# The first FFN as an up pass that shares its time with the weights' quantiser, and a down pass that reads h back from HBM

### What does this kernel compute?

```python
def fp4_quant_dequant(x):            # blocks of 16 along the last dim
    xb = x.reshape(shape[:-1] + (shape[-1] // BLOCK, BLOCK))
    scale = jnp.max(jnp.abs(xb), axis=-1, keepdims=True) / 6.0
    scale = jnp.maximum(scale, jnp.float32(1e-12))
    idx = jnp.searchsorted(_MID, jnp.abs(xb / scale))
    return (_GRID[idx] * jnp.sign(xb / scale) * scale).reshape(shape)

def fp4_linear(x, w):
    return jnp.einsum('bsk,nk->bsn', fp4_quant_dequant(x), fp4_quant_dequant(w))

def ffn(x):                          # w_gate, w_up: 2816 x 1024; w_down: 1024 x 2816
    h = jax.nn.silu(fp4_linear(x, w_gate)) * fp4_linear(x, w_up)
    return fp4_linear(h, w_down)

x = x + 0.5 * ffn(layernorm(x))
x = x + attention(layernorm(x))      # q, k with silu and rotation; sum(q k masked) v; gate; norm; Wo
x = x + 0.5 * ffn(layernorm(x))
```

### What does the change do?

The first FFN becomes two passes. In the up pass the program goes through 101 slots; a slot has at most one chunk of gate and up products (`GU` lists the 96 chunks: first tile by tile for the weight chunks that are there, then chunk by chunk), some pieces of the weights' quantiser (`pieces_by`), and steps of x. The gate and up weights are held as chunks, three of six at a time, and stored to HBM from there; x is kept quantised and transposed for all 16 tiles; h goes to HBM (`s_h`) in f32. In the down pass h is read back, quantised and multiplied by the down weights, with two accumulators. The products that scale x and h by the reciprocal (`block_scale`) stay on VectorE, those of the weights on GpSimd. Attention's weights are loaded by converting DMAs of GpSimd in the down pass, straight into place, and its first three tiles are normalised there. The second FFN's up weights, input and part of the down weights are loaded in attention's last two tiles. The tensors are placed anew for this. The core of the diff:

```diff
-WPIECES = ([("g", r, 0, DM) for r in range(NKI)] + [("u", r, 0, DM) for r in range(NKI)]
+WPIECES = ([(n, r, 0, DM) for m0, mw in CH for n in "gu"
+            for r in range(m0 // TILE, (m0 + mw) // TILE)]
            + [("d", r, c, w) for r in range(DK) for c, w in ((0, 1024), (1024, 1024), (2048, 768))])
+NP = len(WPIECES)
+GU = ([(t, 0) for t in range(4)] + [(t, 1) for t in range(4)]
+      + [(t, c) for t in range(4, NT) for c in (0, 1)]
+      + [(t, c) for c in (2, 3) for t in range(NT)]
+      + [(t, c) for t in range(NT) for c in (4, 5)])
+NGU = len(GU)
+NU = {u: n for n, u in enumerate(GU)}
+LEAD = 4
+SLOTS = LEAD + NGU + 1
+FLUSH = 84
+XSLOT = {-2: 0, -1: 1, 0: 3, 1: 4, 2: 5, 3: 6}
+XSLOT.update({t: 2 * t + 2 for t in range(4, NT)})
...
+HSTEP = {90: (0, "A"), 92: (0, "B"), 94: (1, "A")}
+def pieces_by(s):
+    if s < 3:
+        return 3 * (s + 1)
+    if s < 8:
+        return min(11 + 2 * (s - 3), 19)
+    if s < 36:
+        return 19 + (s - 8) // 4 + 1
+    if s < 68:
+        return 26 + (s - 35) * 29 // 32
+    return min(55 + (s - 67) * 13 // 16, NP)
...
+def grids_by(s):
+    return NP if s >= FLUSH else max(0, pieces_by(s) - 2)
...
+    s_h = nc.dram_tensor("s_h", [NTOK, FFI], F32).ap()
...
+        for s in range(SLOTS):
+            t = XSTEP.get(s, -2)
+            if t >= -1 and t + 5 < NT:
+                y.wait_ge(*at("x_normed0", t + 1))
+                load_x(t + 5)
+            for i in pieces_in(s):
+                if i >= 2 and i + 3 < NP:
+                    y.wait_ge(*at("w_quantised", i - 2))
+                    load_w(i + 3)
+            n = s - LEAD
+            if n in [NU[(0, c)] for c in range(6)]:
+                c = GU[n][1]
+                m0, mw = CH[c]
+                for w in "gu":
+                    y.wait_ge(*at("w_resident", last_piece(c, w)))
+                    landed(y.dma_start(out=s_w[w][:, DK * m0:DK * (m0 + mw)],
+                                       in_=Wc[w][c % 3][:, 0:DK * mw]), f"st_c{w}{c % 3}", c)
+            if n >= 1:
+                t, c = GU[n - 1]
+                m0, mw = CH[c]
+                y.wait_ge(*at("h_made0", n - 1))
+                landed(y.dma_start(out=s_h[rows(t), m0:m0 + mw], in_=hc[(n - 1) % 4][:, 0:mw]),
+                       f"st_h{(n - 1) % 4}", n - 1)
+            if 60 <= s < 64:
+                t = s - 60
+                y.wait_ge(*at("x_normed0", NT - 4 + t))
+                landed(y.dma_start(out=xin0[t][:], in_=dx[rows(t), :]), f"ld_xin0_{t}", NT + t)
+            if FLUSH + 2 <= s < FLUSH + 5:
+                if s == FLUSH + 2:
+                    y.wait_ge(*at("w_quantised", NP - 1))
+                    y.wait_ge(*at("turned0", TURN0[("w", NP - 1)]))
+                load_h(y, s - FLUSH - 2)
...
+    def load_h(y, t):
+        if t == 2:
+            y.wait_ge(*at("gu0", NU[(NT - 1, 3)]))
+            for w in "gu":
+                y.wait_ge(*at(f"st_c{w}0", 3))
+        n = NU[(t, 5)]
+        y.wait_ge(*at(f"st_h{n % 4}", n))
+        y.wait_ge(*at(f"st_h{(n - 1) % 4}", n - 1))
+        landed(y.dma_start(out=hin[t % 3][:], in_=s_h[rows(t), :]), f"ld_hin{t % 3}", t)
+    def down_traffic(y):
+        for k in range(NT + 2):
+            if k + 3 < NT:
+                y.wait_ge(*at("hq_made0", k, "B"))
+                load_h(y, k + 3)
+            t = k - 2
+            if t >= 0:
+                y.wait_ge(*at("x_added0", t))
+                landed(y.dma_start(out=s_x1[rows(t), :], in_=xin0[t % 4][:]),
+                       f"st_x0_{t % 4}", t)
+            if 4 <= k + 1 < NT:
+                y.wait_ge(*at(f"st_x0_{(k - 3) % 4}", k - 3))
+                landed(y.dma_start(out=xin0[(k + 1) % 4][:], in_=dx[rows(k + 1), :]),
+                       f"ld_xin0_{(k + 1) % 4}", NT + k + 1)
...
+        y.wait_ge(*at("st_w"))
         for t in range(NT - 4, NT):
             y.wait_ge(*at(f"st_x0_{t % 4}", t))
-        for t in range(3):
-            landed(y.dma_start(out=xl[t][:], in_=s_x1[rows(t), :]), f"ld_xl{t % 3}", t)
-        for n in "qkvo":
-            y.wait_ge(*at("st_a" + n))
-            landed(y.dma_start(out=aw[n][:].rearrange("p (k c) -> p k c", c=DM),
-                               in_=s_a[n].rearrange("(k p) c -> p k c", p=128)), "ld_a" + n)
-        y.wait_ge(*at("st_w"))
-        landed(y.dma_start(out=Z1["Wg"][:], in_=s_w["g"]), "ld_Wg1")
+        y.wait_ge(*at("down0", NT - 1))
+        landed(y.dma_start(out=z["Wg"][:], in_=s_w["g"]), "ld_Wg1")
...
+            if c == NT - 2:
+                y.wait_ge(*at("P", PUSE[("g1", NG - 1, 0)]))
+                y.wait_ge(*at("x_normed", NT - 1))
+                landed(y.dma_start(out=z["Wu"][:], in_=s_w["u"]), "ld_Wu1")
+                for t in range(3):
+                    y.wait_ge(*at(f"st_xr{t % 2}", t))
+                    landed(y.dma_start(out=z["xin"][t][:], in_=s_x2[rows(t), :]),
+                           f"ld_xin1_{t}", t)
+                landed(y.dma_start(out=z["Wd"][:, 0:DLATE], in_=s_w["d"][:, 0:DLATE]),
+                       "ld_Wd1")
         for c in (NT - 2, NT - 1):
             y.wait_ge(*at("att_added", c))
             landed(y.dma_start(out=s_x2[rows(c), :], in_=xr[c % 2][:]), f"st_xr{c % 2}", c)
-        y.wait_ge(*at("intra", NT - 1, 1))
-        landed(y.dma_start(out=Z1["Wu"][:], in_=s_w["u"]), "ld_Wu1")
         y.wait_ge(*at("wo", NT - 1, 1))
-        landed(y.dma_start(out=Z1["Wd"][:], in_=s_w["d"]), "ld_Wd1")
-        for t in range(3):
-            y.wait_ge(*at(f"st_xr{t % 2}", t))
-            y.wait_ge(*at("att_added", NT - 1))
-            y.wait_ge(*at(f"st_xr{NT % 2}", NT - 2))
-            y.wait_ge(*at(f"st_xr{(NT - 1) % 2}", NT - 1))
-            landed(y.dma_start(out=Z1["xin"][t][:], in_=s_x2[rows(t), :]), f"ld_xin1_{t}", t)
+        landed(y.dma_start(out=z["Wd"][:, DLATE:], in_=s_w["d"][:, DLATE:]), "ld_Wd1")
...
+    def up_tensor(t):
+        for s in range(SLOTS):
+            for i in grids_in(s - 1):
+                t.wait_ge(*at("w_quantised", i))
+                turn0(t, ("w", i), wq[i % 3], 0, WPIECES[i][3] // 128)
+            if XSTEP.get(s - 1, -1) >= 0:
+                i = XSTEP[s - 1]
+                t.wait_ge(*at("xq_made0", i))
+                turn0(t, ("x", i), xq0, 0, 8)
+            n = s - LEAD
+            if 0 <= n < NGU:
+                i, c = GU[n]
+                mw = CH[c][1]
+                if i == 0:
+                    for w in "gu":
+                        t.wait_ge(*at("w_resident", last_piece(c, w)))
+                if c == 0:
+                    t.wait_ge(*at("turned_out0", TURN0[("x", i)]))
+                if n >= 2:
+                    t.wait_ge(*at("h_made0", n - 2))
+                for w, ps, name in (("g", psg, "gate0"), ("u", psu, "gu0")):
+                    for kk in range(DK):
+                        m = t.matmul(ps[n % 2][:, 0:mw], xqT0[i][:, kk * 128:(kk + 1) * 128],
+                                     Wc[w][c % 3][:, kk * mw:(kk + 1) * mw],
+                                     start=(kk == 0), stop=(kk == DK - 1))
+                    done(m, name, n)
+    def down_tensor(t):
+        def h_turn(i):
+            t.wait_ge(*at("hq_made0", i, "A"))
+            turn0(t, ("h", i, 0), hq0, 0, 8)
+            t.wait_ge(*at("hq_made0", i, "B"))
+            turn0(t, ("h", i, 1), hq0, 8, 8)
+            turn0(t, ("h", i, 2), hq0, 16, 6)
+        h_turn(0)
+        for i in range(NT):
+            if i + 1 < NT:
+                h_turn(i + 1)
+            t.wait_ge(*at("turned_out0", TURN0[("h", i, 2)]))
+            if i == 0:
+                t.wait_ge(*at("w_resident", NP - 1))
+                t.wait_ge(*at("h_made0", NGU - 1))
+            if i >= 2:
+                t.wait_ge(*at("x_added0", i - 2))
+            ps = (psd, psd2)[i % 2]
+            for hf in range(2):
+                for kk in range(NKI):
+                    m = t.matmul(ps[:, hf * 512:(hf + 1) * 512],
+                                 hqT0[i % 2][:, kk * 128:(kk + 1) * 128],
+                                 Wd0[:, kk * DM + hf * 512:kk * DM + (hf + 1) * 512],
+                                 start=(kk == 0), stop=(kk == NKI - 1))
+            done(m, "down0", i)
...
+        for s in range(SLOTS):
+            if s in XSTEP:
+                t = XSTEP[s]
+                if t + 2 < NT:
+                    statistics(t + 2)
+                if 0 <= t + 1 < NT:
+                    inverse_x(t + 1)
+                if t >= 0:
+                    grid_x(t)
+            for i in pieces_in(s):
+                w = WPIECES[i][3]
+                v.wait_ge(*at(f"ld_wl{i % 5}", i))
+                if i >= 2:
+                    v.wait_ge(*at("w_scaled", i - 2))
+                block_inverse(v, "w", wl[i % 5][:, 0:w], w // 16, wbm, wsh[i % 3],
+                              wiv[i % 2], i)
+                if i >= 2:
+                    grid_w(i - 2)
+            if s == FLUSH:
+                grid_w(NP - 2)
+                grid_w(NP - 1)
```

(192 more changed lines are left out.)

284 lines of the change are left out of this document (205 added, 79 removed).

### What did one profiled run look like?

How to read it: one execution, slowest core, us unless ns; L and a number is a source line. 1 busy time by engine, 2 the same in 40 slices (tenths; PEclk the granted TensorE clock), 3 DMA queues, 4 the chain that set the end, 5 groups by cost and what they waited for, 6 DMA issues and landing times.

```text
span 1768.4 us, 25908 instructions; the slowest of 8 cores (1758.5 to 1768.4 us)
## 1 busy us (share of the span) xinstructions
PE 1373.9 (78%) x8664; PEld 768.4 (43%) x8800; DVE 1165.4 (66%) x1534; ACT 786.6 (44%) x1013; POOL 295.1 (17%) x349
## 2 busy tenths in 40 slices
PE   1222225999999999956699999941399999999996
PEld 1221212455455545424466666620154545454453
DVE  6998974776767676623577776630467777777763
ACT  4888872434343433313355555430234343444341
POOL 4777760000000000000122221110000000000000
PEclk9999998999999999978799999975699999999998
DMA  5445449723131312019222211218100101010000
GB/s 158 151 143 175 143 110 112 125 78 93 57 114 57 114 57 69 13 64 320 93 73 72 73 61 53 68 37 256 64 25 25 48 25 48 25 40 34 35 14 24
DMA packets 35648, 147.91 MB, mean 84 GB/s; under 512 B 4096, under 2 KB 4352, under 8 KB 34880
## 3 DMA queue, kind: packets, MB, share of 16 engines
q1 hardware_dynamic: 34976, 137.61, 24.0%
q0 software_dynamic: 544, 8.65, 4.3%
HBM read 112.44 MB, written 50.86 MB: 92 GB/s over the span
## 4 chain that ended last, share of the span: by engine, by line
PE 66%; DVE 18%; DMA 5%; issue 5%; ACT 2%; SPq 2%; DVEq 1%; POOL 1%; ACTq 0%; another core or an unknown queue 0%; POOLq 0%
PE psd L365 17%; PE psg L352 17%; PE psu L352 17%; PE psP L434 5%; DVE wbm L897 4%; DVE wq L915 4%; PE psT L325 3%; PE psP L455 3%; DMA xin<-s_x 2%; DVE wsh L900 2%; DMA xl<-s_x 2%; PE psP L548 2%; SPq L268 1%; PE psY L410 1%; DVE qr L1048 1%
## 5 line engine op out<-in xcount | busy, mean ns | idle before, releaser
L352 PE MATMUL psu<-Wu,xqT 128*128 128x512 bf16 x1535 | 336.5, 362 | 0.1
L352 PE MATMUL psg<-Wg,xqT 128*128 128x512 bf16 (+1 forms) x1474 | 328.0, 365 | 6.2 <-ACT xqT L721 3.0
L365 PE MATMUL psd<-Wd,hqT 128*128 128x512 bf16 x1376 | 310.3, 382 | 5.2 <-ACT hqT L731 3.6
L352 PEld LDWEIGHTS psu<-Wu,xqT 128*128 128x128 bf16 x1536 | 150.5, 98 | 155.5 <-issue 2.5
L308 PE MATMUL psT<-ident,wq 128*128 128x128 bf16 x528 | 67.1, 306 | 193.1 <-DVE wq L915 193.1
L365 PEld LDWEIGHTS psd<-Wd,hqT 128*128 128x128 bf16 x1408 | 138.3, 98 | 171.8 <-issue 8.1
L352 PEld LDWEIGHTS psg<-Wg,xqT 128*128 128x128 bf16 x1536 | 147.5, 99 | 139.0 <-issue 9.4
L1149 POOL TENSOR_TENSOR wl<-wl,wiv 128x1024 f32<-128x1024 f32 (+1 forms) x68 | 176.9, 2602 | 75.1 <-DVE wiv L903 75.1
L715 ACT ACTIVATE sg<-psg 128x512 f32<-128x512 f32 x192 | 107.8, 562 | 172.5 <-PE psg L352 171.9
L1159 POOL TENSOR_SCALAR rs<-mv 128x1 f32<-128x1 f32 x32 | 8.7, 273 | 870.4 <-DVE mv L952 870.3
L973 DVE TENSOR_TENSOR hB<-sg,psu 128x512 f32<-128x512 f32 (+1 forms) x96 | 57.3, 597 | 135.2 <-PE psu L352 135.2
(11 more groups left out here) (106 smaller groups left out, 2124.7 us busy)
## 6 DMA issues: line engine op xcount, KB each, us to landing
wl<-wgate SPq DMA_DIRECT2D x22, 512.0 KB, 3.6
wl<-wup SPq DMA_DIRECT2D x22, 512.0 KB, 3.6
xin<-x SPq DMA_DIRECT2D x16, 512.0 KB, 6.5
wl<-wdown SPq DMA_DIRECT2D x16, 512.0 KB, 3.5
s_x<-xin SPq DMA_DIRECT2D x16, 512.0 KB, 2.7
xl<-s_x SPq DMA_DIRECT2D x16, 512.0 KB, 5.9
xr<-s_x SPq DMA_DIRECT2D x16, 512.0 KB, 4.5
s_x<-xr SPq DMA_DIRECT2D x16, 512.0 KB, 2.6
```

Of the source, the lines that this page charges most:

```text
L352: m = t.matmul(ps[n % 2][:, 0:mw], xT[:, kk * 128:(kk + 1) * 128], z["W" + w][:, kk * FFI + m0:kk * FFI + m0 + mw], start=(kk == 0), stop= ...
L365: m = t.matmul(psd[:, hf * 512:(hf + 1) * 512], z["hqT"][:, kk * 128:(kk + 1) * 128], z["Wd"][:, kk * DM + hf * 512:kk * DM + (hf + 1) * 512],
```

### What were the times without the change?

| what | time |
|---|---|
| median of the measured runs | 1769.19 us |
| the profiled execution: its own time, its span | 1770.01 us, 1768.4 us |
| weights' quantiser | to 262 us of the span |
| first FFN, to the end of its last down product | about 262 to 784 us |
| first projection of attention starts | 804.1 us |
| last output product of attention ends | about 1201 us |
| first gate product of the second FFN starts | 1256.8 us |
| busy over the span: PE, DVE, ACT, POOL | 1373.9, 1165.4, 786.6, 295.1 us |
| HBM read and written | 112.44 MB, 50.86 MB |

### Faster or slower?

Faster: a run takes 4.6% less time than it did.

The changed kernel is faster: ratio to the kernel before 0.9539, 95% interval 0.952 to 0.9557. It took 1685.61 to 1689.10 us, against 1769.22 us before and 1634 us forecast.

A forecast was written before the change was run, and what follows sets the result against it. VectorE was taken to bound the quantiser and TensorE the first FFN. Overlapping them saves 84 us, changed loads 18 and 38 us, together 140 us, 1629 us; a few added for coupled slots give 1634 us, range 1605 to 1672 us.

The forecast's parts named there:

- the two passes: First FFN, up pass and down pass: last down product near 700 us against 784 us, 84 us less.
- 8% of VectorE's work: Up pass: allowance for engine waits, raising VectorE's 376 us to 406 us.
- the last slots: End of the up pass: 17 slots without weights at TensorE's pace, 45 us less some 9 us of VectorE's already counted.
- the start: Beginning of the up pass: costs 20 to 35 us.
- The work: Up pass: VectorE 376 us before waits; TensorE 2 x 168 us of products and 50 to 75 us of transposes.
- its way to a slower kernel: 101 slots each losing 1.5 us more than summed, down pass slowed by h's loads: near 1785 us, chance 0.03.
- its likeliest sum: Whole kernel: 140 us less gives 1629 us, and a few more for slots coupling four engines give 1634 us.
- the room in HBM: First FFN: h's added trip through HBM has room, at 84 to 139 GB/s.
- The steady tile: Down pass: VectorE needs 11.6 us and 1.2 us for the addition, with gaps about 13.2 us a tile.
- the gap before the second FFN: After attention: VectorE's 41.7 us wait for input nearly all goes, with loads issued during attention, 38 us less.
- the step into attention: After the first FFN: the first projection's 20 us wait falls to some 2 us, 18 us less.
- What TensorE needs for a unit: Up pass: TensorE's gate and up products, taken as 2 x 168 us in all.

### Why the prediction missed its size

The direction was right: 4.6% faster, where 7.6% was forecast, 1634 us; the range of 1605 to 1672 us did not hold the measured 1686 to 1689 us.

- **The main cause of the gain is that loads were moved forward; the overlap of quantiser and FFN brought little as it stands.** On core 0 the span fell by 89 us. 41.8 us of it lie between attention and the second FFN, 16.7 us between the first FFN and attention, 15.3 us in attention, and 16.0 us in the two passes, where 84 were forecast; in the mean of the eight cores the passes gave 5 of 74 us. With the second FFN's loads alone put back behind attention the kernel was 35 us slower, at 1734.94 us, and the gap there was 54.0 us instead of 14.5. With attention's weights alone put back behind the first FFN, attention started 9.6 us later after the down pass and took 10.1 us longer. These two account for some 59 of core 0's 89 us.
- **The up pass was forecast to end at 480 us and ended at 525 us.** This is the first step that failed: the waits, put at 8% of VectorE's work, 30 us. (The forecast's own terms, 406 us with the waits, 36 us for the last slots and 20 to 35 us for the start, give 462 to 477 us.) The work was right: VectorE was busy 368 of the 525 us, forecast 376, and TensorE 380, forecast 386 to 411. But each engine runs its slots in program order, and ScalarE had the rounding of a weight piece, for which it must wait for GpSimd's 2.72 us, ahead of the next silu. VectorE waited 79.8 us for silu and 31.9 us for TensorE. With the rounding moved behind the silu, and nothing else changed, the wait for silu was 11.8 us, the pass ended at 486 us and the kernel was 39 us faster. The forecast had such a loss in the slots as its way to a slower kernel, 152 us; its likeliest sum had the 8% and 5 us more.
- **The down pass was forecast at 220 us and took 243 us** from the end of the up pass to the end of the last product. This is the second step that failed: the room in HBM, read off at 84 to 139 GB/s in other stages, was taken to cover this pass too, and waits for h's loads had no term. The steady tile was right: 12.96 us between h's block maxima in tiles without a wait, forecast 13.2. But h's loads meet the loads of attention's weights, issued at 527.5 to 531.2 us, and the stores of the down weights and of x behind them; between 545 and 670 us the DMA engines were busy all the time, and VectorE waited 20.0 us for h. With attention's loads spread over the later tiles, and nothing else changed, the wait was 3.5 us and the kernel 19 us faster.
- **These two account for the miss.** With the rounding behind the silu and attention's loads spread, both at once, the kernel took 1632 to 1647 us; on core 0 the up pass ended at 485 us and the down products at 712.5 us: the forecast had 480, 700 and 1634. The two passes then bring 71 us of the 84 forecast on core 0, 64 in the mean of the eight cores.
- **What is left over is a lower granted clock on some cores, which the forecast did not have.** In the old kernel the granted clock was 0.99 to 1.00 over most of the first FFN. In each of the six profiled executions of a kernel with the two passes, pairs of neighbouring cores had stretches at 0.81, mostly in the up pass, some in the down pass and behind it: 143 to 161 us on a core, and twice that on cores 6 and 7 of the unedited kernel. With both edits in, the four cores with such a stretch ended the up pass at 497 to 504 us and the other four at 482 to 486, and these four ended at 1617 to 1625 us, ahead of the forecast: the slowest core, which sets the time, was at 1645. In the unedited changed kernel core 7 was 11 us behind core 0 in the up pass and lost 15 us more in the down pass, with the clock at 0.81 in parts of both. The executions of 1686 to 1689 us have a mean of 0.934 to 0.948 on every core, as core 0 has without such a stretch, so their miss seems to owe little to it; no trace of them shows it. No run removes it, and what brings it was not tried. The second FFN is untouched: 512.3 us against 511.6.
- **Right: the gap before the second FFN,** forecast at 38 us less, measured 41.8; **and the step into attention,** 18 us forecast, 16.7 measured, of which putting the weights back took 9.6; whether the rest is the first tiles normalised early was not tried.
- **Not forecast: attention itself, 15.3 us shorter.** The trace shows where: in the old kernel VectorE waited 17.5 us for a tile of attention's input, whose load shared the time with those of attention's weights, and now it waits for none. With the weights loaded at attention's start as in the old kernel the wait was 15.5 us and attention 10.1 us longer. That this wait is all of the 15.3 us is not shown.

What TensorE needs for a unit was taken rightly, as long as the clock is full. In the old kernel's second FFN groups of eight products of 512 columns start 1.73 us apart (1504.50 and 1506.23 us), 216 ns each. The Trainium skill, page "TensorE: Matmul & The Clock Gate", section "Wait — 56ns, not 53.3ns?", states 215.7 ns at 2.4 GHz and 426.7 ns at 1.2 GHz; the trace agrees at the first level.

### What carries over to other kernels?

When two stages are merged into slots, summing each engine's work gives only the floor: write down, engine by engine, what stands ahead of the instruction that frees the shared buffer, and move behind it everything that waits for a third engine. Before a pass is given a round trip through HBM, list all transfers issued in that same pass, not the mean rate of the stages as they were, and issue those that are needed last only once the dense part is over. Price the gaps between stages first: here they gave more than half of 89 us. And read a change on all cores: one core showed 16 us gained in the passes, the slowest a loss of 13.

### What did the runs show of the hardware?

- While four converting loads (f32 in HBM to bf16 on the chip) of GpSimd's queue ran beside h's loads, from 545 to 670 us, the DMA engines showed a busy share of 1.00 at 263 GB/s. In the old kernel, plain loads at a share near 1.0 moved 318 GB/s (1215 to 1230 us) and 352 GB/s (812 to 825 us). By queue, 6.85 MB of the converting loads took 36.9% of the engines' time and 25.96 MB of the others 63.2%: 2.2 times as much for each MB. But the profile counts a converting load by the bf16 bytes that it writes: its queue shows 8.65 MB for matrices of 16.8 MB in f32, and of the 135.50 MB that the whole kernel read from HBM the other queue can have read 118.2 (183.76 MB moved, 65.54 of them written), which leaves 17.3. Counted as read, an estimate from these rows, it is 1.1 times as much for each MB, and 318 GB/s in all. The Trainium skill, page "DMA: Bandwidth & Descriptors", section "Where 436 GB/s comes from", gives about 358 GB/s as a core's limit on HBM; the plain loads come near it, and the mixture, counted as read, lies with them.
- With converting copies from HBM to HBM beside h's loads, VectorE waited 31.1 us for a single load of 1.4 MB (31.1 to 33.4 us on the eight cores); with the converting loads into place never more than 8.5 us on any core. The copies go in 544 packets and the loads into place in 4384, for the same 8.65 MB; whether that is why the copies are so much worse was not tried.
- A small operation of VectorE, the scale of 128x64, ended only when GpSimd's running product had. On core 0 of the old kernel 65 of the 68 began while GpSimd multiplied a piece, and each ended 42 to 79 ns after that product, most of them lasting 0.60 us, as at 100.61 us; those that met none took 0.20 us, as at 168.70 us in the new up pass. There the mean fell from 581 to 281 ns, which the forecast had not taken off. The maxima of a whole piece, taken beside GpSimd too, show no such wait: 1.17 us in the mean in the old quantiser, 1.18 in the up pass.
- The cores of one execution spread over 31 us where they spread over 10 us before, in step with mean granted clocks of 0.912 to 0.946. From 250 to 380 us core 7 had 0.81 and core 0 had 1.00 in the same program, and where one core had 0.81 its neighbour had it too (2 and 3, 6 and 7). Not every dense stretch has it: from 1300 to 1600 us TensorE of core 7 was busy 300 of 300 us at 1.00, in both kernels.
